# A different order table for the work of a head pair in a fused attention and feed-forward kernel

## The diff under test

The string PATTERN is replaced. The letters are the same in number and kind (80 s, 80 p, 80 c, 8 t, 8 g, 4 v, 8 o, 4 z), and the items of each letter keep their order among themselves; only how the letters interleave differs. The table is used for all 16 pairs. Nothing else of the program's text changes; bank numbers, buffer turns and semaphore counts are derived from the list as before.

```diff
 PATTERN = """
-cccscspcsptcs
-cpposscscccs
-ppcpcsccspogstgppcs
-pspcscsccpcps
-pcszspoccsvs
-pptvccsscppcscs
-sccspppcpscoccs
-ccsppppsszptccps
-sccsscpcps
-cpcsccscppcscs
-poccgsppstspccpps
-sccpsscpcs
-pspsvcpsps
-pocssccppccscs
-pccpscsgppss
-pztgpppsppsppss
-ppogssvspps
-pccccscpcscspcs
-cpscpscpcgttss
-pgpppspspppss
-oz
+ccccpsspsctcspcsspoc
+ccscsppccppsscocstgg
+ccssspppppcccppcpscs
+ocscsvpsstcppccssccv
+sccpspcppscsccpoccss
+scpctpzsppscpsccscsp
+cpsppcccspcsppcosscc
+cgscpspsptpsscppcpcs
+pcczspspcscpccspcoss
+csvppsspzcscpsppcspp
+cpsspstgssppgspppspo
+sgscssvcscppppccscps
+spctcsggsscptsppcspp
+scpppcppsosz
 """.split()
```

## What the kernel has to compute

```python
# attention
q = einsum('bsd,dhk->bshk', resid, W_Q); k, v likewise          # B=2, S=2048, D=256, H=16, d_head=64
scores = einsum('bqhc,bshc->bhqs', q, k) / sqrt(64)
scores = where(causal_mask, MASK_FILL, scores)
z = einsum('bhqs,bshc->bqhc', softmax(scores), v)
attn = einsum('bqhc,chd->bqd', z, W_out) + b_out
x = layernorm(resid + attn)
# feed-forward, F=1024, weights (q - 128) * scales by groups of 128
h = layernorm(x) * ln_gamma + ln_beta
y = silu(h @ w1 + fc1_bias) @ w2 + fc2_bias
out = layernorm(x + (x + 0.5 * y))
```

## The kernel as it stood

| | before |
|---|---|
| time, median of 3 | 1753.89 us (1752.57 to 1754.09) |
| the profiled execution's own time | 1755.52 us |
| its span in the profile | 1753.7 us |
| granted TensorE clock, mean | 0.994 |
| PE (TensorE matmul) busy | 1684.7 us, 96% |
| PEld (TensorE weight load) busy | 1154.1 us, 66% |
| DVE (VectorE) busy | 1425.2 us, 81% |
| ACT (ScalarE) busy | 1498.8 us, 85% |
| POOL (GpSimd) busy | 1359.4 us, 78% |

### Its profile

One profiled execution on the slowest core, in us unless ns is written; L12 is line 12 of the kernel. 1 busy time (PEld: TensorE's weight loads), 2 busy tenths in 40 slices (PEclk: granted clock), 3 DMA queues, 4 the chain that ended last, 5 costly groups with the idle time before them and its releaser, 6 DMA issues.

```text
span 1753.7 us, 54055 instructions
## 1 busy us (share of the span) xinstructions
PE 1684.7 (96%) x21839; PEld 1154.1 (66%) x21839; DVE 1425.2 (81%) x3368; ACT 1498.8 (85%) x3169; POOL 1359.4 (78%) x833
## 2 busy tenths in 40 slices
PE   4999999999999999999999999999999998899997
PEld 2656666666666666666666666666666666677765
DVE  7989798978787878888889888888878782888785
ACT  4789999999999999999999999999999994355355
POOL 3778989898989898989897989897989895224233
PEclk9999999999999999999999999999999999999999
DMA  4013111111121202151212020202020232032210
GB/s 138 14 26 98 26 50 26 50 26 50 23 53 20 56 15 58 17 156 40 58 18 56 18 58 18 58 17 59 17 59 17 81 118 88 20 136 73 88 70 25
DMA packets 113209, 91.83 MB, mean 52 GB/s; under 512 B 73152, under 2 KB 100032, under 8 KB 111808
## 3 DMA queue, kind: packets, MB, share of 16 engines
q1 hardware_dynamic: 112960, 88.38, 18.6%
HBM read 33.82 MB, written 20.97 MB: 31 GB/s over the span
## 4 chain that ended last, share of the span: by engine, by line
PE 72%; ACT 15%; DVE 5%; issue 4%; POOL 3%; DMA 1%; SPq 1%; DVEq 0%; ACTq 0%
PE psum L1131 12%; PE psum L984 10%; PE psum L1014 10%; PE psum L1018 10%; PE psum L955 7%; PE psum L1042 5%; ACT p_parts L686 5%; PE psum L1040 5%; PE psum L1044 5%; ACT p_full L687 5%; PE psum L969 4%; POOL p_parts L582 2%; PE psum L1020 1%; DMA ka<-ka 1%; ACT qa L672 1%
## 5 line engine op out<-in xcount | busy, mean ns | idle before, releaser
L582 POOL TENSOR_TENSOR p_parts<-p_full,p_parts 128x1024 f16<-128x1024 f32 (+1 forms) x640 | 1161.2, 1840 | 190.2 <-ACT p_full L687 188.2
L686 ACT ACTIVATE p_parts<-psum 128x512 f16<-128x512 f32 (+3 forms) x1280 | 730.1, 571 | 52.6 <-PE psum L1018 33.4
L687 ACT ACTIVATE p_full<-psum 128x512 f32<-128x512 f32 (+3 forms) x1280 | 737.8, 579 | 0.0
L753 DVE TENSOR_REDUCE row_max<-psum 128x1 f32<-128x512 f32 x768 | 484.0, 681 | 15.5 <-PE psum L984 12.2
L1040 PE MATMUL psum<-v,p_parts 128*128 128x65 f16 x4352 | 486.8, 193 | 7.2 <-POOL p_parts L582 4.4
L1042 PE MATMUL psum<-v,p_parts 128*128 128x64 f16 x4352 | 488.3, 194 | 0.0
L1044 PE MATMUL psum<-v,p_parts 128*128 128x65 f16 x4352 | 485.9, 192 | 0.0
L1040 PEld LDWEIGHTS psum<-v,p_parts 128*128 128x128 f16 x4352 | 406.4, 97 | 82.1 <-POOL p_parts L582 11.0
L1042 PEld LDWEIGHTS psum<-v,p_parts 128*128 128x128 f16 x4352 | 402.5, 97 | 70.2
L1014 PE MATMUL psum<-qa,ka 128*128 128x512 f16 (+3 forms) x1280 | 443.5, 347 | 4.5 <-ACT p_full L687 3.9
L1018 PE MATMUL psum<-qb,kb 128*128 128x512 f16 (+3 forms) x1280 | 443.2, 347 | 2.6 <-DVE qb L766 2.4
(11 more groups left out here) (147 smaller groups left out, 2531.4 us busy)
## 6 DMA issues: line engine op xcount, KB each, us to landing
zT_dram<-z_T SPq DMA_DIRECT2D x16, 1024.0 KB, 4.6
qb<-qa SPq DMA_DIRECT2D x128, 64.0 KB, 1.9
ka<-ka SPq DMA_DIRECT2D x128, 64.0 KB, 1.9
shared_z<-zT_dram SPq DMA_DIRECT2D x4, 2048.0 KB, 8.3
x_hi<-zT_dram SPq DMA_DIRECT2D x4, 2048.0 KB, 9.8
shared_z<-xT_dram SPq DMA_DIRECT2D x8, 512.0 KB, 7.1
x_lo<-x_dram SPq DMA_DIRECT2D x8, 512.0 KB, 10.3
out_dram<-qa SPq DMA_DIRECT2D x8, 512.0 KB, 3.3
```

The source lines that it names most:

```text
L582: nc.gpsimd.tensor_tensor(p_lo[:, at % NP, cols], p_full[:, at % NP, cols], p_hi[:, at % NP, cols], ALU.subtract).then_inc(probs_split, 1)
L686: nc.scalar.activation(p_hi[:, at % NP, to], lane_bank(a)[:, P * f:QB], ACT.Exp, scale=1.0 / SCORE)
L687: nc.scalar.activation(p_full[:, at % NP, to], lane_bank(a)[:, P * f:QB], ACT.Exp, scale=1.0 / SCORE).then_inc(lane_read, 1)
L753: nc.vector.reduce_max(most, bank, AX.X).then_inc(ring_read, 1)
```

## Measured

Slower: a run takes 7.5% more time than it did.

| | before | after |
|---|---|---|
| time, median | 1753.57 us (1752.57 to 1754.09, 4 runs) | 1884.96 us (1883.99 to 1885.12, 4 runs) |
| ratio, 95% interval | | 1.0753 (1.074 to 1.0766) |
| span, mean granted clock | 1753.7 us, 0.994 | 1883.1 us, 0.974 |

The account below looks back on a forecast made before the run. The prediction took TensorE to bound the kernel in attention. Its terms, -3 us on turns, -6 us on score banks and +2 us on GpSimd, summed to -7 us, from 1753.9 to about 1747 us, range 1728 to 1770 us.

Parts of the forecast that it names:

- A projection inside a run of scores gives ScalarE time to empty banks: Attention's score-bank waits: projections placed inside score runs were to save a quarter of 26 us, 6 us.
- Burstier products cost 2 us: Attention's products following their scores by few tiles: 2 us added to the 5.4 us wait for GpSimd.
- Chunks further ahead of the turns save 3 us: More chunks before two of eight turns: half of the 5.6 us wait on the turns saved, 3 us.
- The way to the other side: Score runs stall TensorE about a microsecond more per pair, late products likewise: about 1770 us; chance of slower 0.35.

## Looking back

### Why the prediction was wrong

The prediction was 1747 us, in a range of 1728 to 1770 us; the kernel took 1884.96 us. It read the engine right: TensorE bounds attention, with about 1% of named idle time in the stretches of before, so a new order had little to win and could only lose much. It then priced the order by three waits that the old trace already named: for a score bank, for GpSimd's low halves and for the turned maxima. The step that failed is that it put every other wait at nothing. The largest cost came from one that the old trace hardly had, the wait of the next pair's first chunk for its keys, with the lower clock behind it.

**The main cause: a chunk too close behind the projection of its keys.** The first chunk of the next pair needs k0, the projection of that pair's first 512 keys. After TensorE has projected k0, ScalarE evicts its two halves and a DMA copies them to the other rows. The old table has eight letters between the two, and 5.5 us of TensorE's work from the projection's start to that chunk (an estimate from 0.22 us for a matmul of 512 columns, 0.06 us for one of 128 and 0.03 us for one of a product); the new one has one letter and 1.8 us. Counted from the projection's last matmul, which starts 1.1 us in, that is 4.4 and 0.7 us. One pair of the kernel before has that matmul (L955) and the chunk (L984) 4.4 us apart, with no wait:

```profile
390.65 0.38 PE L955 MATMUL psum<-x_hi,w_lo 128*128 128x512 f16 x1
395.02 0.71 PE L984 MATMUL psum<-ka,qa 128*128 128x128 f16 x4
```

One pair of the changed kernel, ScalarE first, then the chain's DMA piece, then TensorE (start, duration, line; idle time and its releaser in brackets; L948 is the projection, L977 the chunk, L1007 and L1011 a score tile):

```profile
417.94 0.60 ACT L679 ACTIVATE p_parts<-psum 128x512 f16<-128x512 f32 x1
418.43 0.59 ACT L680 ACTIVATE p_full<-psum 128x512 f32<-128x512 f32 x1
418.91 0.60 ACT L679 ACTIVATE p_parts<-psum 128x512 f16<-128x512 f32 x1
419.39 0.62 ACT L680 ACTIVATE p_full<-psum 128x512 f32<-128x512 f32 x1
419.86 0.63 ACT L679 ACTIVATE p_parts<-psum 128x512 f16<-128x512 f32 x1
420.34 0.65 ACT L680 ACTIVATE p_full<-psum 128x512 f32<-128x512 f32 x1
420.82 1.23 ACT L668 ACTIVATE ka<-psum 64x512 f16<-64x512 f32 x2
...
422.16 1.91 DMA ka<-ka
...
418.80 0.38 PE L948 MATMUL psum<-x_hi,w_lo 128*128 128x512 f16 x1
419.08 0.39 PE L1007 MATMUL psum<-qa,ka 128*128 128x512 f16 x1
419.31 0.38 PE L1011 MATMUL psum<-qb,kb 128*128 128x512 f16 x1
424.32 0.27 PE L977 MATMUL psum<-ka,qa 128*128 128x128 f16 x1 [4.64 <-DMA ka<-ka]
424.38 0.63 PE L1007 MATMUL psum<-qa,ka 128*128 128x512 f16 x1
424.81 0.63 PE L1011 MATMUL psum<-qb,kb 128*128 128x512 f16 x1
```

The projection's last matmul starts at 418.80. ScalarE is still exponentiating three score tiles and reaches the keys at 420.82, evicts until 422.05, the copy lands at 424.07, and the chunk starts at 424.32: 5.5 us of latency, with 0.4 us of matmuls to cover it. This repeats pair after pair, 61.5 us over 14 of them between 100 and 1400 us, against 2.2 us before. Over the whole execution the chunks' matmuls waited 68.7 us for the copy, against 3.9 us before:

```profile
L977 PE MATMUL psum<-ka,qa 128*128 128x512 f16 (+3 forms) x1280 | 385.7, 349 | 73.8 <-DMA ka<-ka 68.7
L984 PE MATMUL psum<-ka,qa 128*128 128x512 f16 (+3 forms) x1280 | 382.4, 347 | 10.3 <-DMA ka<-ka 3.9
```

The Trainium skill, "DMA: Bandwidth & Descriptors", section "Anatomy of one DMA — SWDGE (gpsimd) path", fits a DMA of GpSimd's queue as about 2.0 us plus the bytes at 436 GB/s, for 64 KB an estimate of 2.15 us; this copy, from SyncE's queue, took 1.91 us, a little less. Moving the first three chunks, the first behind three more scores and a values projection, took 59.8 us off the loss, and displacing only the k0 projection in the old table, to 2.1 us ahead of the chunk, added 64.4 us (one run). In a pair of that kernel, where ScalarE had no scores queued, the latency was 3.9 us, which the old order's 4.4 us just cover. In the new order ScalarE gets to the keys 2.0 us behind the start of the last matmul (418.80 to 420.82), and the cover is gone. The cause is shown from both sides.

**A consequence that no wait in the trace before could price: the clock.** The scores of 512 columns at 424.38 and 424.81 start 0.43 us apart; before the wait they start 0.23 us apart (419.08 and 419.31). The stretches around it (granted clock is the third number from the end):

```profile
404.30:419.30 15.00, 14.86 (x213) 9.57 (x210) 7.43 (x18) 14.52 (x31) 13.96 (x9) 1.00 0.16 33
419.30:424.30 5.00, 0.38 (x2) 0.01 (x1) 1.57 (x3) 3.81 (x8) 3.19 (x2) 0.91 0.17 39
424.30:430.00 5.70, 5.68 (x33) 3.82 (x34) 1.46 (x4) 2.06 (x4) 3.17 (x2) 0.50 0.00 0
430.00:432.00 2.00, 2.00 (x52) 1.80 (x51) 1.22 (x5) 1.09 (x2) 0.00 (x0) 0.94 0.00 0
```

TensorE worked 0.38 us of 5.00, and then ran 5.7 us at 0.50, the 1.2 GHz level, before it was back at 2.4 GHz. The Trainium skill, "TensorE: Matmul & The Clock Gate", section "Back-to-back issue gap", gives for matmuls by themselves a gap of N / 1.2 ns at the low level and N / 2.4 + 2.5 ns at the high one, by estimate 427 and 216 ns for 512 columns; the trace agrees (0.43 and 0.23 us). For a stream of weight loads and matmuls the same section has about 131 ns at 512 columns; here, where each matmul has its load, the 0.23 us decide. With matmuls on constants filling the same wait, the mean clock rose from 0.974 to 0.995 and the kernel gained 26.6 us, though it did more work and reached the chunk no sooner (5.5 us behind the projection's last matmul, as without them). With the 64.8 us by which the waits grew, that is about 91 of the 131.4 us, an estimate that takes the two to add up. Work at the low clock counts as busy, which is part of why TensorE's busy time grew by 44 us with the same instructions.

**"A projection inside a run of scores gives ScalarE time to empty banks": wrong in sign.** The prediction took 6 us off for it. The loads' wait for a bank rose from 23.5 to 55.1 us between 100 and 1400 us. In the trace a projection of queries or keys occupies TensorE 1.29 us, but its two evictions occupy ScalarE for 1.23 to 1.39 us, so it drains nothing from the queue of the engine that had 3 to 5% to spare. How much of the growth comes from this and how much from the runs of scores was not separated. With all letters but the last 59 new, the scores' loads waited 55.9 us for a bank between 100 and 1400 us, where the old table had 23.5. The prediction also added the matmuls' 2.5 us to the loads' 23.5 us, which are largely the same gaps.

**"Burstier products cost 2 us": too small.** With those same 213 new letters and the old last 59 the loads of the products waited 25.0 us for GpSimd instead of 5.4 us. Those letters alone made the kernel 48.3 us slower, and the three growths that the loads' rows show between 100 and 1400 us, 32.4 us on banks, 19.6 us on GpSimd and 5.4 us on the turned maxima (8.8 instead of 3.4), add up to 57.4 us. That is more than TensorE stood idle by: its idle time in the same stretch grew by 27 us (15.4 to 42.2 us), as a load can wait while a matmul runs. So these waits are the likely cause of the 48.3 us, but their shares are not shown, and which runs of letters are to blame was not separated.

**"Chunks further ahead of the turns save 3 us": not seen.** In the changed kernel the scores' loads waited 3.0 us for the turned maxima instead of 3.4 us, but the turns themselves waited 8.5 us for VectorE's maxima (4.2 us of it once, some 0.3 us in 13 other places), a wait without a row before. The prediction had counted the turns that gained distance; others lost it: before the last turn of a pair's own blocks, VectorE's last chunk is followed by `pssps` (about 2.2 us of TensorE's work) instead of `sgppsspz` (3.9 us), and the next pair's first two turns have 3 chunks and 1 behind their block instead of 8 and 4. The wait of 4.2 us, at 119.00 us, is at the last own turn of the first pair. The other 13 are all at the first own turn of a pair:

```profile
448.09 0.08 PEld L984 LDWEIGHTS psum<-ident,neg_max 128*4 128x4 f32 x1 [0.33 <-DVE neg_max L750]
```

With the first 213 letters new and the last 59 old these 13 are gone and the 4.2 us stay.

**The way to the other side** named the score banks and late products, a microsecond each in each of 16 pairs, with 1770 us. From 1754 us that sum gives 1786 us; 1770 us has only one of the two. Both mechanisms exist, but they belong to the smaller part of the loss; the first chunk's wait and its clock were not among the ways considered. Of the 131.4 us, the last 59 letters make 90.0 us when put behind the old ones, and moving the first chunks takes away 59.8 us. Of the last 59 letters' cost some 23 us (71.6 - 48.3) to 30 us (90.0 - 59.8) stay. There, in the trace with the first chunks moved, ScalarE works without a gap from 403 to 411 us while projections and scores alternate; this was read from the trace and not isolated.

### What to carry to other kernels

In a hand-ordered pipeline, check each consumer against the whole chain of its producer (eviction queue + eviction + copy, here 5.5 us), not only against the waits that the present trace shows: a wait that an order hides well has no row, and a new order can bring it back at full length. Count an item on every engine that it touches before calling it slack for one of them. When TensorE's idle time is bunched in single waits of several microseconds, look at the granted clock behind them too; here it cost 26.6 us beside waits of 68.7 us.

### What the runs showed of the hardware

In the stretches looked at, the clock fell where TensorE had stood idle. Taken in stretches of 4 us from 140 to 1500 us, the granted clock was below 0.97 in 14 places of the changed kernel, each at or right behind the wait at the first chunk, in 2 of the kernel before (from 1468 us, where attention ends), and in none with that wait filled by matmuls. Matmuls that serve nothing were worth more than rest: 15 x 20 added ones of 512 columns made this kernel 26.6 us faster. A shorter wait cost less than in proportion: with waits of 2.0 us at most (10.1 us in all) the mean clock was 0.993 and 2 places were low, with waits of 2.7 us (38.3 us in all) it was 0.985 with 10 places, against 0.994 before and 0.974 with waits of 4.4 us.
